# Local attention in a chain of six layers: the product of probabilities and values moved half a step later

## The chip, the cores and the metric

The kernel runs on one core of one Trainium2 chip. The metric is the device time of one execution in microseconds (us). The engines are named as the profile names them: PE is TensorE (with PEld for its weight loads), DVE is VectorE, ACT is ScalarE, POOL is GpSimd, and SP is SyncE, which here only issues DMA transfers. PSUM is spoken of in eight banks of 512 float32 columns, `bank(0)` to `bank(7)`.

## What is computed

Two sequences of 1024 tokens with 128 channels pass through a gated linear attention (phase one of the kernel), then through six layers of local attention and feed-forward (phase two), then a last normalisation (phase three). The change lies in phase two. One of its layers, cut to what matters:

```python
def attn_layer(x, Wqkv, qs, ksc, Wo):
    q, k, v = jnp.split(x @ Wqkv, 3, -1)          # 16 heads of 64
    q, k = l2norm(q) * qs, l2norm(k) * ksc
    q = q * cos * scale + rotate_half(q) * sin * scale
    k = k * cos * inv + rotate_half(k) * sin * inv
    # windows of 32 queries look at 64 keys: their own window and the one before
    sim = where(mask, -max, einsum('bhwie,bhwje->bhwij', bq, bk2) * 8)
    out = einsum('bhwij,bhwje->bhwie', softmax(sim), bv2)
    return out.reshape(b, n, 1024) @ Wo
def ffn_layer(x, g, bln, W1, b1, W2, b2):
    a, gate = jnp.split((layernorm(x) * g + bln) @ W1 + b1, 2, -1)   # 341 each
    return a * gelu(gate) @ W2 + b2
x = attn_layer(shift_tokens(x), ...) + x
x = ffn_layer(shift_tokens(x), ...) + x
```

## The kernel before

A tile is 128 tokens of one of the two sequences. A layer has 8 positions, each a pair of tiles (seq 0 and seq 1), so six layers make 48 pairs or 96 tiles, numbered through. Phase two is a pipeline written out by hand: each engine runs a function `step(a)` once for every tile `a`, in order, and inside it works on several tiles at once. `a.lag(n)` is the tile n steps older, `a.back(n)` the pair n pairs older. In the kernel before, one step does, for tile

- `a`: the projections of keys and queries (PE), their multiplication by the rotation tables out of PSUM (DVE, `turn_keys`, L1255, here called the k turn and the q turn), the squares for the norms (ACT, `squares`), and the halves added up (POOL, `add_turned`, `halve_squares`);
- `v = a.lag(2)`: the projection of the values into banks 0 and 1 (PE), their copy to `vn` (ACT, L1200), and two DMAs from `vn` to `vs` (`halo` and `shift`, SP), which give the keys of the window before;
- `m = a.lag(2)`: the scaling by the inverse norms (POOL, `normalise`, L848);
- `t = a.lag(3)`: the transposition of keys and queries into banks 5 and 6 (`turn_heads`), their copies (ACT, `keys_out`, `queries_out`), the scores into the same banks, the softmax (DVE maxima, differences, sums, reciprocals; ACT exponentials; the products `pn` by POOL for the first eight blocks, L898, and by DVE for the rest, L1403), the transposition of `pn` into banks 5 and 6 (PE, `probabilities`, L931) and its copy to `pT` (ACT, `probabilities`, L1146);
- `o = a.lag(4)`: the product of probabilities and values into banks 2 and 3 (PE, `values`, L983, 64 matmuls) and its copy to `oT` (ACT, `outputs`, L1117).

A step whose tile has seq 0 is called an even step below, one with seq 1 an odd step. Once a pair, other work joins. Even step: layernorm of pair `f = a.back(3)` (PE turns `xm` and `xn`, DVE, POOL), its hidden layer (PE, `hidden`, L945, eight matmuls) and the gelu (ACT, L1153). Odd step: the last, narrow chunk of the hidden layer and its gelu, the second linear layer (L1068), the product with `Wo` (`mix_heads`, L1074, 16 matmuls) into bank 4, the Newton chain for the inverse norms (DVE, `inverse_norms`) and the additions to the residual (`add_hidden`, `add_attention`).

Gelu and exponential need different tables of ACT, so two table loads are made in each pair. The compiler puts a load ahead of the first activation that needs it. The kernel has one tiny exponential on a tile `warm` (L1186, odd step), which draws the load of that table to a place ahead of the softmax.

Each engine takes its instructions strictly in the order of its `step`, and waits by semaphores. In the order of PE before: projection of k, `values(o)`, the last hidden chunk (odd step), turn of k and q heads, projection of q with two more turns in between, the turn of `xm` (even step), scores, projection of v, the second linear layer (odd step), the turn of `xn` (even step), `probabilities(t, 0)`, the hidden layer (even step), `probabilities(t, 1)`, `mix_heads` (odd step).

The weights of a layer are split in two parts for the projections at the layer's start: those of k and q between the last step of a layer and the first of the next (`round_kq` on ACT, `rest_of_kq` on DVE), those of v one pair later (`round_v`, `rest_of_v`).

Of the kernel before, what the change touches and what calls it, by code (L numbers as in the profile page):

```python
# [17 lines left out]
ALU = mybir.AluOpType  # L18
# [550 lines left out]
def phase_two(nc, stack, new_sem, new_sb, bank, env):  # L569
# [43 lines left out]
    warm = sb("warm", [P, 1])  # L613
# [38 lines left out]
    warmed = sem("warmed")  # L652
# [19 lines left out]
    def run(engine, step, round_kq=None, round_v=None):  # L672
# [65 lines left out]
    with nc.Block() as block:  # L738

        @block.sync  # L740
        def _(sp):
# [34 lines left out]
            for seq in range(2):  # L776
                shift(Tile(0, seq))
# [3 lines left out]
            load_rope(3, 1)  # L781
            sp.wait_ge(w_split, W_CHUNKS)
# [5 lines left out]
            def start_of_layer(l, more):  # L788
# [7 lines left out]
                pair_of_tiles(l * POS + 1, 1)  # L796
                sp.wait_ge(last_done, l * POS)
                load_w1(l)
                sp.wait_ge(y2_done, l * POS)
                load_w2(l)  # L800
# [5 lines left out]
            for pair in range((DEPTH - 1) * POS + 2, TILES // 2):  # L806
                pair_of_tiles(pair, pair % 2, pair + 3 < TILES // 2)
# [4 lines left out]
        def _(pool):  # L812
# [38 lines left out]
            def step(a):  # L851
# [11 lines left out]
                if m.live:  # L863
# [4 lines left out]
                    normalise(m, 1)  # L868
# [12 lines left out]
                if a.live:  # L881
                    pool.wait_ge(k_turned, a.index + 1)
                    add_turned(a, 0, k_sum)
                if nxt.live:
                    nc.gpsimd.tensor_tensor(lo[:, :], whole, hi[:, :].bitcast(F32),
                                            ALU.subtract).then_inc(x_split, 1)
                if a.live:
                    pool.wait_ge(k_squared, a.index * 2 + 2)
                    halve_squares(0, k_halved)
                    pool.wait_ge(q_squared, a.index * 2 + 2)  # L890
                    halve_squares(1, q_halved)
                if a.seq == 0 and f.live:
                    inverse_deviation(f)
                if t.live:
# [23 lines left out]
        def _(pe):  # L918
# [70 lines left out]
            def step(a):  # L989
                v, t, o = a.lag(2), a.lag(3), a.lag(4)  # L990
                w, f, g = a.back(2), a.back(3), a.back(3)
                first_half, second_half = a.seq == 0, a.seq == 1
                if a.live:
# [5 lines left out]
                    wait(pe, v_out, (a.index - 2) * 2)  # L999
                    for j in range(2):  # L1000
                        project(a, j, j).then_inc(k_done, 1)
                if o.live:

                    pe.wait_ge(v_shifted[o.seq], (o.pair + 1) * 16)
                    pe.wait_ge(q_squared, so_far(a) * 2)
                    pe.wait_ge(q_turned, so_far(a))
                    values(o, 0)
                    values(o, 1)
                if second_half and g.live:

                    pe.wait_ge(gelu_done, g.pair + 1)
                    columns = (slice(0, TWO), slice(TWO, 2 * TWO))
                    hidden(1, NCH - 1, LAST_BANK, columns[0])
                    hidden(0, NCH - 1, LAST_BANK, columns[1]).then_inc(last_done, 1)
                if t.live:
                    pe.wait_ge(k_hat, t.index * 2 + 1)
                    turn_heads(t, 0, 0).then_inc(tk_done, 1)
                    pe.wait_ge(q_hat, t.index * 2 + 1)
                    turn_heads(t, 1, 0).then_inc(tq_done, 1)

                def project_q(j):
                    if o.live:
                        pe.wait_ge(o_out, o.index * 2 + j + 1)
# [18 lines left out]
                if first_half and f.live:  # L1042
# [8 lines left out]
                    last.then_inc(ln_in, 1)  # L1051
                if t.live:
# [4 lines left out]
                if v.live:  # L1057
                    pe.wait_ge(w_split, (v.layer + 1) * W_CHUNKS)
                    pe.wait_ge(k_squared, so_far(a.lag(-1)) * 2)
                    pe.wait_ge(k_turned, so_far(a.lag(-1)))  # L1060
                    for half in range(2):
                        project(v, half, 4 + half).then_inc(v_done, 1)
                if second_half and g.live:
# [6 lines left out]
                    last.then_inc(y2_done, 1)  # L1070

# [7 lines left out]
                if first_half and f.live:  # L1079
                    pe.wait_ge(xn_ready, f.pair + 1)  # L1080
                    for b in range(2):
                        last = turn(bank(LN_BANK)[:, TWO + b * P:TWO + (b + 1) * P], xn[:, b, :])
                    last.then_inc(xn_turned, 1)
# [22 lines left out]
        def _(act):  # L1106
# [49 lines left out]
            def step(a):  # L1156
                v, t, o = a.lag(2), a.lag(3), a.lag(4)
# [429 lines left out]
```

## Time and profile before

| | |
|---|---|
| median of three runs | 2217.2 us (2216.13 to 2219.28) |
| the profiled execution | 2219.02 us, span 2216.7 us |
| PE, busy | 1785.8 us, 81% |
| PEld, busy | 1390.9 us, 63% |
| DVE, busy | 1543.7 us, 70% |
| ACT, busy | 1374.9 us, 62% |
| POOL, busy | 1463.6 us, 66% |
| mean granted clock of PE | 0.934 |

The span is that from the first to the last instruction. A busy PE is not PE at its peak, as matmuls are pipelined. Phase one takes the first 160 us, phase two goes from there to 2200 us, and phase three takes the last 16 us. Phase two is very regular: outside the first pairs and the starts of layers, pair after pair looks alike to a few hundredths of a microsecond, so one pair read closely stands for the phase.

### The profile page before, as it was taken

What the parts mean: (1) busy time and instruction counts of PE and PEld (TensorE: products, weight loads), DVE (VectorE), ACT (ScalarE), POOL (GpSimd) and SP (SyncE); (2) the same over time, 40 slices, a digit from 0 to 9 for tenths busy, and PEclk for the clock granted to TensorE, in tenths of its full rate; (3) what the DMA queues carried; (4) which work ended last, traced back from release to release, by engine and by line L of the source; (5) the groups of instructions that cost most, each with busy time, mean ns of one, the idle gap of its engine ahead of it and who ended that gap; (6) DMA issues with size and microseconds to landing.
All of it is one profiled execution on the core that took longest, in us unless ns stands there. A gap on an engine that the chain in (4) does not pass through costs nothing. (4 is left out here: it accounts for less than half of the span.)

```text
span 2216.7 us, 51057 instructions
## 1 busy us (share of the span) xinstructions
PE 1785.8 (81%) x18608; PEld 1390.9 (63%) x18608; DVE 1543.7 (70%) x2890; ACT 1374.9 (62%) x2438; POOL 1463.6 (66%) x1497
## 2 busy tenths in 40 slices
PE   6746888878888878888878888878888878888885
PEld 2234666766666656666657666656666667666663
DVE  5966677677676677677667677677677677677644
ACT  3024666666766766766766666666676666676762
POOL 3939767667767657767657767757767667667721
PEclk9967999999999999999999999999999999999997
DMA  4001110111111012110111110102110111110100
GB/s 116 0 5 51 32 32 26 29 32 63 42 31 31 24 33 63 42 31 24 31 32 64 42 31 24 31 23 73 39 34 24 31 29 38 42 31 24 30 28 20
DMA packets 48083, 78.91 MB, mean 36 GB/s; under 512 B 13428, under 2 KB 32258, under 8 KB 47810
## 3 DMA queue, kind: packets, MB, share of 16 engines
q1 hardware_dynamic: 47938, 76.94, 12.4%
q8 instruction: 96, 1.57, 0.3%
q14 instruction: 49, 0.40, 0.1%
HBM read 25.80 MB, written 1.05 MB: 12 GB/s over the span
## 5 line engine op out<-in xcount | busy, mean ns | idle before, releaser
L1255 DVE TENSOR_TENSOR kq<-PS,turn_tab 128x1024 f32<-128x1024 f32 x192 | 235.2, 1225 | 435.9 <-PE PS L928 417.1
L848 POOL TENSOR_TENSOR kq<-kq,inv 128x512 f32<-128x512 f32 x384 | 396.7, 1065 | 144.2 <-DVE inv L1281 144.2
L841 POOL TENSOR_TENSOR sqr<-sqr 128x512 f32<-128x512 f32 x192 | 244.8, 1277 | 160.5 <-ACT sqr L1112 160.4
L1146 ACT ACTIVATE pT<-PS 64x512 f32<-64x512 f32 x384 | 227.8, 593 | 156.0 <-PE PS L931 151.5
L835 POOL TENSOR_TENSOR kq<-kq,kq_sin 128x512 f32<-128x512 f32 x192 | 244.2, 1272 | 106.9 <-DVE kq_sin L1255 102.5
L926 PE MATMUL PS<-w_hi,x_hi 128*128 128x512 f32 x576 | 271.0, 470 | 48.7 <-DVE w_lo L1422 29.5
L931 PE MATMUL PS<-ident,pn 128*128 128x128 f32 x768 | 138.7, 310 | 183.0 <-POOL pn L898 136.7
L1117 ACT ACTIVATE o_T<-PS 128x512 f32<-128x512 f32 x192 | 109.7, 601 | 259.5 <-PE PS L983 259.5
L836 POOL TENSOR_TENSOR kq<-kq,kq_sin 128x512 f32<-128x512 f32 x192 | 244.3, 1272 | 0.0
L931 PEld LDWEIGHTS PS<-ident,pn 128*128 128x128 f32 x768 | 96.7, 156 | 233.1 <-POOL pn L898 167.6
L1112 ACT ACTIVATE sqr<-PS 128x512 f32<-128x512 f32 x384 | 208.8, 596 | 50.4 <-DVE kq_sin L1255 47.9
L898 POOL TENSOR_TENSOR pn<-ex,er 128x512 f32<-128x512 f32 x96 | 100.0, 1042 | 202.4 <-DVE er L1309 202.4
L1255 DVE TENSOR_TENSOR kq_sin<-PS,turn_tab 128x1024 f32<-128x1024 f32 x192 | 233.3, 1215 | 0.0
L928 PE MATMUL PS<-w_hi,x_lo 128*128 128x512 f32 x576 | 232.6, 404 | 0.0
L927 PE MATMUL PS<-w_lo,x_hi 128*128 128x512 f32 x576 | 232.6, 404 | 0.0
L1131 ACT ACTIVATE qbd<-PS 64x512 f32<-64x512 f32 x384 | 226.8, 591 | 2.8 <-PE PS L931 0.6
L957 PEld LDWEIGHTS PS<-kT,qbd 128*64 128x64 f32 x6144 | 194.7, 138 | 43.7 <-issue 43.7
L957 PE MATMUL PS<-kT,qbd 128*64 128x64 f32 x6144 | 221.2, 225 | 0.0
L931 PE MATMUL PS<-ident,kq 128*128 128x128 f32 x1536 | 217.7, 274 | 2.6 <-ACT qbd L1131 1.4
L945 PE MATMUL PS<-xnT,w 128*128 128x256 f32 (+1 forms) x576 | 202.7, 507 | 4.6 <-ACT ge L1153 2.0
L931 PEld LDWEIGHTS PS<-ident,kq 128*128 128x128 f32 x1536 | 181.3, 141 | 39.7 <-issue 4.6
L983 PE MATMUL PS<-pT,vs 128*64 128x64 f32 x3072 | 195.6, 229 | 0.7 <-ACT pT L1146 0.7
(139 smaller groups left out, 3813.4 us busy)
## 6 DMA issues: line engine op xcount, KB each, us to landing
vs<-vn SPq DMA_DIRECT2D x96, 384.0 KB, 3.4
vs<-vn SPq DMA_DIRECT2D x94, 128.0 KB, 2.3
wkq<-in_Wqkv SPq DMA_DIRECT2D x12, 512.0 KB, 5.1
rope_in<-in_rope SPq DMA_DIRECT2D x48, 128.0 KB, 3.1
w_v<-in_Wqkv SPq DMA_DIRECT2D x6, 512.0 KB, 6.7
w_o<-in_Wo SPq DMA_DIRECT2D x6, 512.0 KB, 4.3
w<-in_W SPq DMA_DIRECT2D x6, 341.0 KB, 4.7
X<-in_x SPq DMA_DIRECT2D x2, 512.0 KB, 5.0
```

The costliest lines, as they stand in the source:

```text
L835: nc.gpsimd.tensor_tensor(whole[:, :, 0:HALF], whole[:, :, 0:HALF], sines[:, :, HALF:DH], ALU.add)
L836: nc.gpsimd.tensor_tensor(whole[:, :, HALF:DH], whole[:, :, HALF:DH], sines[:, :, 0:HALF], ALU.add).then_inc(done, 1)
L841: nc.gpsimd.tensor_tensor(part[:, :, 0:HALF], part[:, :, 0:HALF], part[:, :, HALF:DH], ALU.add).then_inc(done, 1)
L848: nc.gpsimd.tensor_tensor(part, part, by.unsqueeze(2).to_broadcast([P, 8, DH]), ALU.mult).then_inc(hat, 1)
L926: nc.tensor.matmul(bank(b), hi, w_hi[:, columns], start=True, stop=False)
L927: nc.tensor.matmul(bank(b), hi, w_lo[:, columns], start=False, stop=False)
L928: return nc.tensor.matmul(bank(b), lo, w_hi[:, columns], start=False, stop=True)
L931: return nc.tensor.transpose(dst, src, ident[:, :])
L957: last = nc.tensor.matmul(bank(S_BANK + half)[rows:rows + 64, block_at * KEYS:(block_at + 1) * KEYS], qbd[:, h2, win].rearrange("p a i -> ...
L1131: last = nc.scalar.activation(qbd[rows, 4 * j:4 * j + 4, :, half, :], bank(T_BANKS[1])[rows, :].rearrange("p (h w i) -> p h w i", w=WINDOW ...
L1146: last = nc.scalar.activation(pT[rows, 4 * half:4 * half + 4, :, wi, :], bank(S_BANK + half)[rows, :].rearrange("p (g h i) -> p g h i", h= ...
L1255: return nc.vector.tensor_tensor(dst, src, wide(turn_tab[a.par][:, n, c, :]), ALU.mult)
```

## The change

- `values(o)` moves on PE from just behind the projection of k to a place behind the projection of v (and behind the second linear layer in an odd step), ahead of `probabilities(t, 0)`. In an even step the turn of `xn` stands between its two halves. Its copies `outputs(o)` move on ACT from the head of the step to a place behind the copies of the values.
- The last hidden chunk moves on PE from ahead of the head turns to just ahead of the scores, and its gelu on ACT from ahead of `keys_out` to behind the second `queries_out`.
- The values are projected for tile `t = a.lag(3)`, not `a.lag(2)`. `halo` and `shift` follow on SP. `round_v` and `rest_of_v` move one step later, from between a pair of steps to between an even and an odd step.
- POOL's step is put in a new order: half of `normalise`, then `add_turned` for k and both `halve_squares`, then the splitting of x and `pn`, then the other half of `normalise`.
- A tiny gelu on a second column of `warm` draws the gelu table load to a place right behind the second exponential of an even step.
- The head turns on PE now wait for the copies of the previous tile's `pT` out of banks 5 and 6 (`pt_out`), which `values` did before.
- The rotation tables are loaded one pair further ahead, and the loads of W1 and W2 are issued between the two tiles of a pair.

```diff
@@ run(engine, step, round_kq, round_v): first_pairs
             both(l * POS, 0)
+            step(Tile(l * POS + 1, 0, 1))
             if round_v is not None:
                 round_v(l)
-            both(l * POS + 1, 1)
+            step(Tile(l * POS + 1, 1, 1))
@@ SP
-            def pair_of_tiles(pair, par, rope_too=True):
+            def pair_of_tiles(pair, par, rope_too=True, between=None):
                 for seq in range(2):
                     halo(Tile(pair, seq, par))
                     shift(Tile(pair, seq, par))
+                    if seq == 0 and between is not None:
+                        between()
                 if rope_too:
-                    sp.wait_ge(tab_ready, pair + 2)
-                    load_rope(pair + 3, 1 - par)
+                    sp.wait_ge(tab_ready, pair + 3)
+                    load_rope(pair + 4, par)
...
@@ POOL
                     normalise(m, 0)
-                    normalise(m, 1)
+                if a.live:
+                    pool.wait_ge(k_turned, a.index + 1)
+                    add_turned(a, 0, k_sum)
+                    pool.wait_ge(k_squared, a.index * 2 + 2)
+                    halve_squares(0, k_halved)
+                    pool.wait_ge(q_squared, a.index * 2 + 2)
+                    halve_squares(1, q_halved)
+                if a.seq == 0 and f.live:
+                    inverse_deviation(f)
                 if nxt.live:
...
                                             ALU.mult).then_inc(x_rounded, 1)
                     pool.wait_ge(x_rounded, nxt.index + 1)
-                if a.live:
-                    pool.wait_ge(k_turned, a.index + 1)
-                    add_turned(a, 0, k_sum)
-                if nxt.live:
-                    nc.gpsimd.tensor_tensor(lo[:, :], whole, hi[:, :].bitcast(F32),
-                                            ALU.subtract).then_inc(x_split, 1)
-                if a.live:
-                    pool.wait_ge(k_squared, a.index * 2 + 2)
-                    halve_squares(0, k_halved)
-                    pool.wait_ge(q_squared, a.index * 2 + 2)
-                    halve_squares(1, q_halved)
-                if a.seq == 0 and f.live:
-                    inverse_deviation(f)
                 if t.live:
...
+                elif m.live:
+                    normalise(m, 1)
+                if nxt.live:
+                    nc.gpsimd.tensor_tensor(lo[:, :], whole, hi[:, :].bitcast(F32),
+                                            ALU.subtract).then_inc(x_split, 1)
+                if m.live and t.live:
+                    normalise(m, 1)
@@ PE
-                    wait(pe, v_out, (a.index - 2) * 2)
+                    wait(pe, v_out, (a.index - 3) * 2)
                     for j in range(2):
                         project(a, j, j).then_inc(k_done, 1)
-                if o.live:
-
-                    pe.wait_ge(v_shifted[o.seq], (o.pair + 1) * 16)
-                    pe.wait_ge(q_squared, so_far(a) * 2)
-                    pe.wait_ge(q_turned, so_far(a))
-                    values(o, 0)
-                    values(o, 1)
-                if second_half and g.live:
-
-                    pe.wait_ge(gelu_done, g.pair + 1)
-                    columns = (slice(0, TWO), slice(TWO, 2 * TWO))
-                    hidden(1, NCH - 1, LAST_BANK, columns[0])
-                    hidden(0, NCH - 1, LAST_BANK, columns[1]).then_inc(last_done, 1)
                 if t.live:
                     pe.wait_ge(k_hat, t.index * 2 + 1)
+                    wait(pe, pt_out, t.index * 2 - 1)
                     turn_heads(t, 0, 0).then_inc(tk_done, 1)
                     pe.wait_ge(q_hat, t.index * 2 + 1)
+                    wait(pe, pt_out, t.index * 2)
                     turn_heads(t, 1, 0).then_inc(tq_done, 1)
 
                 def project_q(j):
-                    if o.live:
-                        pe.wait_ge(o_out, o.index * 2 + j + 1)
+                    wait(pe, o_out, o.index * 2 + j - 1)
...
+                if second_half and g.live:
+
+                    pe.wait_ge(gelu_done, g.pair + 1)
+                    columns = (slice(0, TWO), slice(TWO, 2 * TWO))
+                    hidden(1, NCH - 1, LAST_BANK, columns[0])
+                    hidden(0, NCH - 1, LAST_BANK, columns[1]).then_inc(last_done, 1)
                 if t.live:
                     pe.wait_ge(tk_out, t.index * 2 + 2)
                     scores(t, 0)
...
-                        project(v, half, 4 + half).then_inc(v_done, 1)
+                        project(t, half, 4 + half).then_inc(v_done, 1)
...
                     last.then_inc(y2_done, 1)
+                if o.live:
+
+                    pe.wait_ge(v_shifted[o.seq], (o.pair + 1) * 16)
+                    pe.wait_ge(q_squared, so_far(a.lag(-1)) * 2)
+                    pe.wait_ge(q_turned, so_far(a.lag(-1)))
+                    values(o, 0)
+                if first_half and f.live:
+                    pe.wait_ge(xn_ready, f.pair + 1)
+                    for b in range(2):
+                        last = turn(bank(LN_BANK)[:, TWO + b * P:TWO + (b + 1) * P], xn[:, b, :])
+                    last.then_inc(xn_turned, 1)
+                if o.live:
+                    values(o, 1)
...
@@ ACT
-                if o.live:
-                    if o.seq == 0:
-                        wait(act, wo_done, o.pair)
-                    outputs(o, 0)
-                    outputs(o, 1)
-                if a.seq == 1 and g.live:
-                    act.wait_ge(last_done, g.pair + 1)
-                    gelu(g, NCH - 1, LAST_BANK, slice(0, TWO)).then_inc(gelu_last_done, 1)
...
                     keys_out(t, 1)
                     queries_out(t, 1)
+                if a.seq == 1 and g.live:
+                    act.wait_ge(last_done, g.pair + 1)
+                    gelu(g, NCH - 1, LAST_BANK, slice(0, TWO)).then_inc(gelu_last_done, 1)
                 if a.live:
                     act.wait_ge(q_turned, a.index + 1)
...
                     exponential(t, 1)
-                if v.live:
-                    wait(act, v_halo[v.seq], v.pair * 16)
+                if a.seq == 0 and f.live:
+                    wait(act, gelu_warmed, f.pair)
+                    nc.scalar.activation(warm[:, 1:2], warm[:, 1:2], ACT.Gelu, scale=0.0).then_inc(gelu_warmed, 1)
+                if t.live:
+                    wait(act, v_halo[t.seq], t.pair * 16)
                     for half in range(2):
...
                     act.wait_ge(s_done, t.index * 2 + 2)
+                if o.live:
+                    if o.seq == 0:
+                        wait(act, wo_done, o.pair)
+                    outputs(o, 0)
+                    outputs(o, 1)
+                if t.live:
+                    nc.scalar.activation(kT[t.seq][:, :, 0:WIN], kT[t.seq][:, :, P:P + WIN], ACT.Copy,
+                                         scale=col(first, t.lag(-2).pos)).then_inc(k_halo, 1)
                     wait(act, pv_done, t.index * 2)
                     probabilities(t, 0)
-                    nc.scalar.activation(kT[t.seq][:, :, 0:WIN], kT[t.seq][:, :, P:P + WIN], ACT.Copy,
-                                         scale=col(first, t.lag(-2).pos)).then_inc(k_halo, 1)
                     probabilities(t, 1)
```

## Rows read from the trace of the kernel before

**Rows 1.** Busy time in one stretch of a pair's length.

```profile
core 0: us, PE busy (x) PEld busy (x) DVE busy (x) ACT busy (x) POOL busy (x), PEclk, DMA share, GB/s
1286.00:1327.00 41.00, 34.58 (x384) 27.55 (x383) 28.67 (x54) 27.60 (x50) 28.45 (x31) 0.96 0.11 30
```

**Rows 2.** Timeline of DVE: the same instruction in two odd steps running.

```profile
start us, us, engine line op out<-in xcount [idle before <-releaser]
1284.95 1.21 DVE L1410 TENSOR_REDUCE ss<-sqr 128x32 f32<-128x1024 f32 x1
...
1325.89 1.21 DVE L1410 TENSOR_REDUCE ss<-sqr 128x32 f32<-128x1024 f32 x1
```

**Rows 3.** Timeline of PE, even step.

```profile
1288.86 0.59 PE L926 MATMUL PS<-w_hi,x_hi 128*128 128x512 f32 x1
...
1290.53 0.34 PE L983 MATMUL PS<-pT,vs 128*64 128x64 f32 x4
...
1292.55 1.09 PE L931 MATMUL PS<-ident,kq 128*128 128x128 f32 x8
...
1295.08 0.39 PE L928 MATMUL PS<-w_hi,x_lo 128*128 128x512 f32 x1
...
1296.71 0.39 PE L950 MATMUL PS<-masks,ident 128*128 x1 [0.59 <-ACT kT L1123]
...
1302.20 0.44 PE L931 MATMUL PS<-ident,xn 128*128 128x128 f32 x2 [1.02 <-DVE xn L1326]
1304.23 0.66 PE L931 MATMUL PS<-ident,pn 128*128 128x128 f32 x4 [1.60 <-POOL pn L898]
```

**Rows 4.** Timeline of PE, the odd step that follows.

```profile
1308.50 0.47 PE L926 MATMUL PS<-w_hi,x_hi 128*128 128x512 f32 x1
...
1310.06 0.34 PE L983 MATMUL PS<-pT,vs 128*64 128x64 f32 x4
...
1313.12 1.04 PE L931 MATMUL PS<-ident,kq 128*128 128x128 f32 x8
...
1315.61 0.40 PE L928 MATMUL PS<-w_hi,x_lo 128*128 128x512 f32 x1
...
1317.31 0.39 PE L950 MATMUL PS<-masks,ident 128*128 x1 [0.87 <-ACT kT L1123]
...
1324.30 0.66 PE L931 MATMUL PS<-ident,pn 128*128 128x128 f32 x4 [1.23 <-POOL pn L898]
1326.03 0.65 PE L931 MATMUL PS<-ident,pn 128*128 128x128 f32 x4 [1.07 <-DVE pn L1403]
```

**Rows 5.** Timeline of DVE, both steps.

```profile
1289.63 0.86 DVE L1336 TENSOR_TENSOR xm<-PS,XS 64x256 f32<-64x256 f32 x2
...
1295.51 1.23 DVE L1255 TENSOR_TENSOR kq<-PS,turn_tab 128x1024 f32<-128x1024 f32 x1 [2.34 <-PE PS L928]
...
1316.04 1.23 DVE L1255 TENSOR_TENSOR kq<-PS,turn_tab 128x1024 f32<-128x1024 f32 x1 [3.34 <-PE PS L928]
```

**Rows 6.** Timeline of ACT, from the even step into the odd one.

```profile
1303.89 1.07 ACT L1200 ACTIVATE vn<-PS 128x512 f32<-128x512 f32 x2
...
1306.23 0.51 ACT L1206 ACTIVATE kT<-kT,first 128x256 f32<-128x256 f32 x1
1308.78 1.20 ACT L1146 ACTIVATE pT<-PS 64x512 f32<-64x512 f32 x2 [2.04 <-PE PS L931]
1310.00 1.28 ACT L1153 ACT_TABLE_LOAD   x1
1311.29 0.84 ACT L1153 ACTIVATE ge<-PS,b_all 128x256 f32<-128x256 f32 x2
...
1313.84 0.60 ACT L1123 ACTIVATE kT<-PS 128x512 f32<-128x512 f32 x1
...
1316.99 1.20 ACT L1131 ACTIVATE qbd<-PS 64x512 f32<-64x512 f32 x2
```

**Rows 7.** DMA issues of the whole run: size, us to landing.

```profile
vs<-vn SPq DMA_DIRECT2D x96, 384.0 KB, 3.4
```

**Rows 8.** Timeline of ACT and DVE: splitting the v weights in one layer.

```profile
1164.88 1.15 ACT L1217 ACTIVATE w_hi<-w_v 128x512 fp32r<-128x512 f32 x2
...
1167.84 2.32 DVE L1422 TENSOR_TENSOR w_lo<-w_v,w_hi 128x512 fp32r<-128x512 f32 x2
```

More of the change, by code:

```diff
@@ L612, in phase_two @@
     pn = sb("pn", [P, BLOCKS, KEYS])
-    warm = sb("warm", [P, 1])
+    warm = sb("warm", [P, 2])
     oT = sb("o_T", [P, PAIRS, 2, P])
@@ L651, in phase_two @@
     pv_done, o_out = sem("pv_done"), sem("o_out")
-    warmed = sem("warmed")
+    warmed, gelu_warmed = sem("warmed"), sem("gelu_warmed")
     wo_done = sem("wo_done")
@@ L775, in _ @@
             load_rope(1, 1)
-            for seq in range(2):
-                shift(Tile(0, seq))
             sp.wait_ge(tab_ready, 1)
@@ L781, in _ @@
             load_rope(3, 1)
+            for seq in range(2):
+                shift(Tile(0, seq))
+            sp.wait_ge(tab_ready, 3)
+            load_rope(4, 0)
             sp.wait_ge(w_split, W_CHUNKS)
@@ L795, in start_of_layer, with load_hidden @@
                     load_wv(l + 1)
[L796 to L800, printed above, removed]
+                def load_hidden():
+                    sp.wait_ge(last_done, l * POS)
+                    load_w1(l)
+                    sp.wait_ge(y2_done, l * POS)
+                    load_w2(l)
+                pair_of_tiles(l * POS + 1, 1, between=load_hidden)
             with nc.sync.Fori(1, DEPTH - 1) as l:
@@ L806, in _ @@
             for pair in range((DEPTH - 1) * POS + 2, TILES // 2):
-                pair_of_tiles(pair, pair % 2, pair + 3 < TILES // 2)
+                pair_of_tiles(pair, pair % 2, pair + 4 < TILES // 2)
         INIT = 8
@@ L989, in step @@
             def step(a):
-                v, t, o = a.lag(2), a.lag(3), a.lag(4)
+                t, o = a.lag(3), a.lag(4)
                 w, f, g = a.back(2), a.back(3), a.back(3)
@@ L1056, in step @@
                     scores(t, 1)
-                if v.live:
-                    pe.wait_ge(w_split, (v.layer + 1) * W_CHUNKS)
+                if t.live:
+                    pe.wait_ge(w_split, (t.layer + 1) * W_CHUNKS)
                     pe.wait_ge(k_squared, so_far(a.lag(-1)) * 2)
@@ L1077, in mix_heads @@
                     return last
[L1079 to L1083, printed above, removed]
                 if t.live:
@@ L1156, in step @@
             def step(a):
[L1157 removed]
+                t, o = a.lag(3), a.lag(4)
                 f, g = a.back(3), a.back(3)
[L1159 to L1166 removed]
                 if t.live:
@@ L1185, in step @@
                     wait(act, warmed, t.pair)
-                    nc.scalar.activation(warm[:, :], warm[:, :], ACT.Exp, scale=0.0).then_inc(warmed, 1)
+                    nc.scalar.activation(warm[:, 0:1], warm[:, 0:1], ACT.Exp, scale=0.0).then_inc(warmed, 1)
                 if t.live:
@@ L1195, in step @@
                     exponential(t, 1)
[L1196 to L1197 removed]
+                if a.seq == 0 and f.live:
[3 more added lines that the diff above has]
+                    wait(act, v_halo[t.seq], t.pair * 16)
                     for half in range(2):
[L1199 to L1200 removed]
+                        act.wait_ge(v_done, t.index * 2 + half + 1)
+                        nc.scalar.activation(vn[t.seq][:, half * BANK:(half + 1) * BANK], bank(half),
                                              ACT.Copy).then_inc(v_out, 1)
+                    act.wait_ge(s_done, t.index * 2 + 2)
+                if o.live:
[3 more added lines that the diff above has]
+                    outputs(o, 1)
                 if t.live:
[L1203 removed]
+                    nc.scalar.activation(kT[t.seq][:, :, 0:WIN], kT[t.seq][:, :, P:P + WIN], ACT.Copy,
+                                         scale=col(first, t.lag(-2).pos)).then_inc(k_halo, 1)
                     wait(act, pv_done, t.index * 2)
                     probabilities(t, 0)
[L1206 to L1207 removed]
                     probabilities(t, 1)
```

4 lines of the change are left out of this document (removed).

## The prediction

> **What bounds the kernel now.** The table of busy shares comes first: PE leads with 81%, no engine is full. The timeline of one pair in the middle of a layer then shows what fills the rest. The same DVE instruction stands 40.94 us apart in two odd steps running [rows 2]; 48 pairs of that length are 1965 of the 2040 us of phase two, so the question is what sets this 40.94.
>
> Over one pair PE is busy 34.58 us at a granted clock of 0.96 [rows 1], so it is nearly always at the upper of its two levels, 2.4 GHz. Its idle gaps are six: 0.59, 1.02 and 1.60 in the even step [rows 3], 0.87, 1.23 and 1.07 in the odd one [rows 4]. They sum to 6.38, and 34.58 + 6.38 = 40.96 is the pair. Each gap ends on ACT, DVE or POOL. But DVE idles too, and mostly in one place: ahead of the q turn, 2.34 and 3.34 us, released by PE's last q projection [rows 5]. So PE waits for the softmax, and the softmax of the same step waits for PE. They hand one token back and forth:
> - even step: PE from the k projection at 1288.86 to the end of the q projection at 1295.48, 6.62 us; DVE, ACT and POOL until `pn` is there at 1304.23, 8.75; PE to the next step at 1308.50, 4.27 [rows 3, 4];
> - odd step: PE 1308.50 to 1316.01, 7.51; softmax to 1326.03, 10.02 [rows 4]; PE to the next even step, the remaining 3.77.
>
> Sum 40.94. Whatever is taken out of PE's stretch ahead of the q turn shortens the pair, if the rest follows; whatever is put into the gaps at the end costs nothing while it fits.
>
> **Removed from the path.** In the even step `values` takes PE from 1290.53 to 1292.55, 2.02 us, between the k projection and the head turns [rows 3]. In the odd step it and the last hidden chunk take 1310.06 to 1313.12, 3.06 us [rows 4]. At most 5.08 us a pair can be won.
>
> **Even step, new order** (times from its start). k projection to 1.67; head turns, q projections and turns without `values`: the q projection ends at 6.62 - 2.02 = 4.6, about 4.8 with the wait for the first copies of ACT. DVE's k turn runs from about 1.9 to 4.3 (two instructions of 1.23, overlapping by a tenth), so the q turn starts at 4.85 instead of 6.65. DVE is then almost gapless. ACT copies the first heads at 2.35 to 4.0, squares k once the k turn is done, 4.3 to 5.4, then copies the second heads, the keys to 5.9, the queries to 6.9. The scores need those keys: 6.05 instead of 7.85 (1296.71 - 1288.86), a gain of 1.8. So 0.2 of the 2.02 is given back to ACT. Behind the scores the projection of v ends at 10.3. The softmax, moved by 1.8, brings `xn` at 11.5 and `pn` at 13.55. In between PE does the first half of `values` (10.3 to 11.3), turns `xn` (11.55 to 12.0) and does the second half (to 13.0): it fits in the two gaps of 1.02 and 1.60. On POOL the new order puts `pn` right after the squares and x splitting; POOL is free at 11.1 and needed at 12.5. Step length 17.85 instead of 19.64.
>
> **Odd step.** Here the seam counts. ACT's queue after the even step's second exponential (ends at 13.35) is new: table load 1.28 and its tiny gelu 0.1 to 0.2, v copies 1.07, `outputs` (two copies of the same shape, 1.07), key halo 0.51, `pT` twice 1.20, gelu 0.84 [rows 6]. This ends at 20.6, or 2.75 into the odd step, without a gap. PE's new wait for `pT`, the copy of both halves, ends at 1.9 into the step, when PE wants it at 2.1. ACT then copies the first keys by 3.35, so PE's next turn stands at 3.5 instead of 3.3. The q turn starts at 5.05 instead of 7.54. ACT's run from first keys to second queries took 4.35 before (1313.84 to 1318.19) [rows 6] and takes that again, to 7.1; then the late gelu to 7.55; DVE does the last gated product and starts the maxima at 8.5, where it started them at 10.99. The rest follows 2.5 earlier: `pn` of DVE at 15.0 instead of 17.5. PE meanwhile has the scores (6.2 to 9.0), v (to 10.4), the second linear layer (10.5 to 12.0) and `values` (to 14.05), then the first turn of `pn` (to 14.55): it fits. `mix_heads` needs the copies `outputs` of this very step, at 14.8, and gets its slot at 15.5. Step length 18.85 instead of 21.3.
>
> DVE at the next seam: its chain from the reduction `ss` through the Newton chain to the addition's end takes 5.54 (1284.95 to 1290.49) [rows 2, 5]; it starts at 14.9 and ends 1.6 into the even step, and the k projection is ready at 1.9. Just in time.
>
> **Sum.** 1.8 + 2.45 = 4.2 us a pair; PE's gaps shrink from 6.38 to 2.2. This is a schedule in which four engines hand over with tenths to spare, so I take 0.3 off for slips, 3.9. The first pairs have no tile at `t` and `o` yet and the last steps no projections: 46 pairs count. 46 x 3.9 = 179 us.
>
> Against it stands the v weights' splitting, once a layer, six times. It was put where DVE had slack ahead of a q turn that PE delayed; now it lies between an even and an odd step, where ACT is late. ACT rounds only after its gelu, 1.15 us, to 3.9; DVE's 2.32 us of subtraction [rows 8] wait for that chunk by chunk and end near 5.2, and the k turn, queued behind them, starts there instead of at 1.9. The squares of k, on ACT, wait for it, and the second keys and queries behind them: the maxima come 2.7 later. 6 x 2.7 = 16 us.
>
> The other edits I cost at nothing. The shifted values land 3.4 us after issue [rows 7], about 12 us ahead of the `values` that now need them only late in the next step; the rotation tables and W1, W2 have most of a step or more. Without that cover a late `shift` would cost its lateness once a step. The number of table loads stays two a pair. POOL's queue ends at 0.6 into the odd step with `add_turned`, before the k turn there is done.
>
> 2219.0 (the profiled execution) - 179 + 16 = 2056. The median was 1.8 below the profiled time, so 2055.
>
> A row and a rule on the table load: the load takes 1.28 us and the gelu starts 0.01 us after it, the `pT` copies end 0.02 ahead of it [rows 6]; nothing more is paid. The Trainium skill, page "ScalarE: Activation LUTs", section "What ACT_TABLE_LOAD costs", has 1283 ns for the load, as here, and a drain of about 1380 ns with it. By the row the new ACT queue is 7.3 us long, by the page 8.7, which would make the sum about 2119.
>
> **The rivals.**
> - *ACT's queue is longer than summed.* From the even step's exponential to the odd step's it has no gap, and each tenth added shows in both steps' hand-overs. If it were 1.4 us longer (an imprecise wait for `xn`, or for `outputs`), 46 x 1.4 = 64 us of gain go: 2119. For it: the tight 0.2 us at the `pT` wait. Against: all its durations are from rows.
> - *More than forecast.* ACT and the weights hide: 46 x 5.08 = 234, minus 16: 2001. Against it: the squares and the copies of the second heads have a fixed order.
> - *Slower.* The new wait of PE for `pT` at the head turns of the odd step stands ahead of the q projections, and so of everything. ACT now has a table load (1.28) and `outputs` (1.07) ahead of `pT`, and `outputs` itself can wait for PE. With the 16 us of the weights it decides from the point where the copies of `pT` come 3.6 us later than 1.9 into the step (46 x 3.9 = 179 won, 46 x 3.6 = 166 and 16 lost). At 5 us the time is 2055 + 46 x 5 = 2285. Against it: the second half of `values` ends at 13.0 and ACT comes to its copy at about 16.
> - *The time stays.* No engine's work shrinks, only the order. The pair would stay at 40.94 if something else with that period stood behind the path, and the time at 2217. Against it: the longest busy time of an engine in a pair is 34.58 [rows 1]. By the Trainium skill, page "Perfetto Trace Analysis", section "Identifying the Most-Contended Engine", the engine with the highest occupancy is the one to relieve, and PE is not relieved here.
>
> **How the numbers follow.** Forecast 0.62 (own range 2025 to 2085), ACT longer 0.2, more 0.08, slower 0.07, the same 0.03. The range runs from 2015 to 2125, which takes in the longer ACT queue and leaves the ends of the others out. A difference under 0.2% (4.4 us) could not be told from none here. Faster 0.9, same 0.03, slower 0.07.
>
> **What would show it.** In the profile after, the pair of DVE's `ss` should be 37 us apart; `values` should lie between the v projection and the turns of `pn`; DVE's idle time ahead of the q turn should fall to under 1 us a step; ACT should run without a gap from the second exponential to the next step's; the step with the v weights should be 2 to 3 us longer than its neighbours. I am wrong if PE stands at the head turns for `pT`, if `mix_heads` waits for `outputs`, or if the k turn waits for DVE's own Newton chain.

## The result, and the profile after

| | before | after |
|---|---|---|
| median of four runs | 2216.84 us | 2004.66 us (2002.12 to 2007.68) |
| ratio | | 0.9042, 95% interval 0.9026 to 0.9058 |
| span of the profiled execution | 2216.7 us | 2000.3 us |

The change takes 212 us, 9.6%. The forecast was 2055, a gain of 162, and its range began at 2015: the direction was right, the size was not, and the time lies below the range.

The busy times show that nothing was saved by doing less. This is part 1 of the page after:

```profile
PE 1715.0 (86%) x18608; PEld 1330.4 (67%) x18608; DVE 1536.5 (77%) x2890; ACT 1349.0 (67%) x2486; POOL 1457.2 (73%) x1497
```

PE has the same 18608 matmuls as before, in 71 us less of busy time. The stretch of one pair says why (columns as in [rows 1]):

```profile
1148.00:1184.05 36.05, 33.15 (x385) 26.43 (x384) 28.64 (x54) 26.99 (x51) 28.46 (x31) 1.00 0.12 34
```

The granted clock of PE is 1.00, where it was 0.96 [rows 1]. The timeline of DVE, the same instruction as in [rows 2], near the ends of an odd, an even and an odd step:

```profile
1130.43 1.21 DVE L1425 TENSOR_REDUCE ss<-sqr 128x32 f32<-128x1024 f32 x1
1149.08 1.21 DVE L1425 TENSOR_REDUCE ss<-sqr 128x32 f32<-128x1024 f32 x1
1166.32 1.21 DVE L1425 TENSOR_REDUCE ss<-sqr 128x32 f32<-128x1024 f32 x1
```

A pair lasts 35.9 to 36.2 us by turns. Timeline of PE, the rows that answer to [rows 3] and [rows 4]: the start of an even step, then the odd step that follows and the even one after it:

```profile
1134.33 0.59 PE L936 MATMUL PS<-w_hi,x_hi 128*128 128x512 f32 x1
...
1149.81 0.60 PE L941 MATMUL PS<-ident,pn 128*128 128x128 f32 x4
1150.16 0.48 PE L936 MATMUL PS<-w_hi,x_hi 128*128 128x512 f32 x1
...
1152.45 0.66 PE L941 MATMUL PS<-ident,kq 128*128 128x128 f32 x4 [0.65 <-ACT pT L1158]
1153.76 0.63 PE L941 MATMUL PS<-ident,kq 128*128 128x128 f32 x4 [0.65 <-ACT pT L1158]
...
1166.46 0.66 PE L941 MATMUL PS<-ident,pn 128*128 128x128 f32 x4 [0.25 <-DVE pn L1418]
1166.95 3.62 PE L1091 MATMUL PS<-o_T,w_o 128*128 128x256 f32 x16
1170.22 0.59 PE L936 MATMUL PS<-w_hi,x_hi 128*128 128x512 f32 x1
...
1176.32 0.39 PE L960 MATMUL PS<-masks,ident 128*128 x1 [0.99 <-ACT kT L1135]
...
1183.56 0.66 PE L941 MATMUL PS<-ident,pn 128*128 128x128 f32 x4 [0.24 <-POOL pn L901]
1184.05 1.89 PE L955 MATMUL PS<-xnT,w 128*128 128x256 f32 x8
1185.78 0.60 PE L941 MATMUL PS<-ident,pn 128*128 128x128 f32 x4
```

The even step is 15.9 us on PE (1170.22 to 1186.13, the next k projection), the odd one 20.1 (1150.16 to 1170.22). The gaps of 1.60 and 1.07 us ahead of the turns of `pn` have shrunk to a quarter of a microsecond, and those of 1.23 and 1.02 are gone. The hidden layer takes 1.89 us. Before, the same eight matmuls took 3.57 us. The window around them:

```profile
1304.70:1308.10 3.40, 3.40 (x11) 2.58 (x10) 2.02 (x3) 1.96 (x4) 3.40 (x5) 0.51 0.39 116
```

The granted clock is 0.51, the lower level of 1.2 GHz. The stretch follows two gaps, of 1.02 and 1.60 us [rows 3], with only short turns of `xn` and `pn` behind each. I had read the 3.4 us from the start of the layer to the next instruction and taken them for its price. In the first pair of steps of each layer but the first, the trace before has the same eight matmuls in 1.89 us; in nearly all other pairs they took 2.9 to 3.6 us. So the pairs of the kernel before were less alike than I had written: in eight of them the lower clock fell on `mix_heads` too (4.5 to 4.8 us for 3.62), which made the pair about 1 us longer.

Two new waits of PE have come, 0.65 us each, for `pT`. ACT shows what stands behind them. Its timeline from the even step's table load to the odd step's exponential:

```profile
1147.49 1.28 ACT L1205 ACT_TABLE_LOAD   x1
1148.79 0.20 ACT L1205 ACTIVATE warm<-warm 128x1 f32<-128x1 f32 x1
1148.89 1.07 ACT L1210 ACTIVATE vn<-PS 128x512 f32<-128x512 f32 x2
1149.85 1.09 ACT L1129 ACTIVATE o_T<-PS 128x512 f32<-128x512 f32 x2
1150.80 0.53 ACT L1219 ACTIVATE kT<-kT,first 128x256 f32<-128x256 f32 x1
1151.20 2.41 ACT L1158 ACTIVATE pT<-PS 64x512 f32<-64x512 f32 x4
1153.64 0.84 ACT L1165 ACTIVATE ge<-PS,b_all 128x256 f32<-128x256 f32 x2
1154.37 0.60 ACT L1135 ACTIVATE kT<-PS 128x512 f32<-128x512 f32 x1
...
1161.59 0.62 ACT L1152 ACTIVATE ex<-ex 128x512 f32<-128x512 f32 x1
```

There is no idle time from the table load to the first keys, as forecast, and the load costs its 1.28 us and nothing behind it: the tiny gelu starts 0.02 us after it. But the queue is shorter than its durations' sum. From the copies of the values to the first keys it takes 5.48 us (1148.89 to 1154.37), where 1.07 + 1.07 + 0.51 + 2.40 + 0.84 = 5.89 was my sum: most activations start about a tenth before the one ahead of them ends (the gelu behind `pT` does not).

### The profile page after: what moved, and what is told of

Read it like the earlier page. It is cut to its first block and busy times, and to the rows that moved or that the text cites. A ratio compares the mean times of both kernels' runs of the same rounds, so it can differ in the third digit from the quotient of the medians.

```text
span 2000.3 us, 51383 instructions
## 1 busy us (share of the span) xinstructions
PE 1715.0 (86%) x18608; PEld 1330.4 (67%) x18608; DVE 1536.5 (77%) x2890; ACT 1349.0 (67%) x2486; POOL 1457.2 (73%) x1497
## 5 line engine op out<-in xcount | busy, mean ns | idle before, releaser
L856 POOL TENSOR_TENSOR kq<-kq,inv 128x512 f32<-128x512 f32 x384 | 393.9, 1047 | 36.7 <-DVE inv L1296 36.6
L941 PE MATMUL PS<-ident,kq 128*128 128x128 f32 x1536 | 231.6, 279 | 70.1 <-ACT pT L1158 61.9
L1135 ACT ACTIVATE kT<-PS 128x512 f32<-128x512 f32 x192 | 115.5, 602 | 189.7 <-PE PS L941 189.6
L993 PE MATMUL PS<-pT,vn 128*64 128x64 f32 x3072 | 187.8, 223 | 0.0
L993 PEld LDWEIGHTS PS<-pT,vs 128*64 128x64 f32 x3072 | 156.0, 138 | 41.6 <-issue 41.6
L1091 PE MATMUL PS<-o_T,w_o 128*128 128x256 f32 x768 | 173.8, 379 | 0.8 <-ACT o_T L1129 0.8
```

Source lines behind the costliest of these rows:

```text
L856: nc.gpsimd.tensor_tensor(part, part, by.unsqueeze(2).to_broadcast([P, 8, DH]), ALU.mult).then_inc(hat, 1)
L941: return nc.tensor.transpose(dst, src, ident[:, :])
L993: last = nc.tensor.matmul(out[:, :, parity, :], val[:, h * DH:(h + 1) * DH], pT[:, 2 * (h // 4) + parity, h % 4, :, :], start=True, stop=T ...
```

## The experiments

All are variants of the kernel before or after. Spare work writes to places that nobody reads. "The seam" is the passage from the even step to the odd one, and "the key halo" is ACT's copy of a window of keys from one tile to the next (L1219). The length of a pair is read from the starts of DVE's `ss`, as above.

**The clock alone: the gaps of the even step filled.** The kernel before, plus

```diff
+                if first_half and f.live and a.live:
+                    fill(a, 4)      # x_hi, w_hi into bank 4, 512 columns each
                 if first_half and f.live:
                     pe.wait_ge(xn_ready, f.pair + 1)
...
+                if first_half and f.live and a.live:
+                    fill(a, 5)
```

> The kernel before, with nine spare matmuls of 512 columns in each even step (four ahead of the turn of xn, five behind it, into bank 4, which nobody reads before the hidden layer overwrites it). They fill PE's gaps of 1.02 and 1.60 us and change no order. Theory of the clock: those gaps lower the granted clock, so the eight matmuls of the hidden layer, 2.9 to 3.6 us in most pairs and 1.89 in the first pair of each layer, all take 1.89; about 1.4 us in some 43 pairs, 60 us less: 2157. Rival, that order alone counts: the hidden layer may change, the time stays at 2217 or rises a little.

Measured: 2195.9 us, ratio 0.9903 (0.9887 to 0.992). The hidden layer took 1.89 us in all pairs but those at the very end, so the first half of the theory held. The time fell by 21 us and not by 60. Four windows of that run, of one odd step and the start of the next even one:

```profile
1226.00:1231.00 5.00, 4.40 (x73) 3.55 (x74) 4.93 (x9) 4.57 (x8) 2.55 (x2) 1.00 0.02 5
1231.00:1236.00 5.00, 2.70 (x16) 1.96 (x15) 4.60 (x9) 3.17 (x6) 3.50 (x4) 1.00 0.32 86
1236.00:1241.00 5.00, 5.00 (x17) 4.04 (x16) 3.13 (x13) 1.28 (x3) 1.88 (x3) 0.66 0.41 123
1241.00:1246.00 5.00, 5.00 (x82) 4.21 (x81) 3.20 (x4) 1.97 (x4) 3.97 (x5) 1.00 0.07 16
```

The clock now falls behind the gaps of the odd step (PE is busy 2.70 of 5 us there), and `mix_heads` pays: 5.31 us for 3.62 here, 4.6 us or more in 36 of the pairs.

**The gaps of both steps filled.** As above, with `fill(a, 4)` behind the second linear layer and again between the two turns of `pn` in the odd step.

```diff
                     last.then_inc(y2_done, 1)
+                    if a.live:
+                        fill(a, 4)
...
+                if second_half and g.live and a.live:
+                    fill(a, 4)
                 if t.live:
                     probabilities(t, 1)
```

> The kernel before with spare matmuls in the gaps of both steps: four and five in the even one as in the run with the even gaps alone, and four behind the second linear layer and four between the two turns of pn in the odd one. With the even gaps filled, the hidden layer ran at 1.89 us, but mix_heads of the odd steps went from 3.62 to 5.31: the low clock had moved. Theory: with all gaps filled it finds no place; hidden layer 1.89, mix_heads 3.62, granted clock 1.00, and the 60 us of the hidden layer come out: 2157. Rival, that spare work in the gaps costs as much as the clock gives: 2195 or more.

Measured: 2156.76 us, ratio 0.9726 (0.971 to 0.9742). A stretch of 41 us of it:

```profile
1250.00:1291.00 41.00, 37.74 (x402) 29.58 (x401) 29.22 (x56) 27.68 (x50) 29.10 (x32) 1.00 0.12 31
```

The granted clock is 1.00 and the 60 us are there: in the kernel before, work that computes nothing made it 2.7% faster. That the number came out to the microsecond is luck. Most pairs are 39.0 to 39.3 us long, 1.7 less than before and more than the sum had; about ten are 40.3 to 40.8, with an idle time of 0.6 to 0.8 us ahead of the k projection, at the full clock, for which the trace names no cause. Between this kernel and the changed one, both at a clock of 1.00 in the pairs, lie 2156.8 - 2004.7 = 152 us. That is what the reordering is worth without the clock, apart from those ten pairs.

**What the quick hidden layer is worth after the change.** The changed kernel, plus

```diff
+                if first_half and f.live and a.live:
+                    for _ in range(7):
+                        nc.tensor.matmul(bank(GATE_BANK), x_hi..., w_hi[:, 0:BANK], start=True, stop=True)
                 if first_half and f.live:
                     pe.wait_ge(w1_in, ...)      # hidden layer
```

> The changed kernel with seven spare matmuls of 512 columns, about 1.6 us of PE, in each even step ahead of the hidden layer. Theory, that ACT's queue sets the seam: PE has 1.3 us of waiting for pT in the next step, so only 0.3 us a pair comes through: 2019. Rival, that PE's path sets it and the quick hidden layer is worth its full 1.6 us: 46 x 1.6 = 74 more: 2079.

Measured: 2007.81 us, ratio 0.9053 (0.9038 to 0.9068), 3 above the changed kernel. The 1.6 us vanish in PE's two waits for `pT`, which are gone; the pair stays at 36.0. PE is not the bound at this seam. (The run makes PE's work longer and leaves the clock high; it stands for a slow hidden layer only in its length.)

**One more copy on ACT.**

```diff
                     act.wait_ge(s_done, t.index * 2 + 2)
+                if a.seq == 0 and t.live:
+                    nc.scalar.activation(spare, ident (four times over), ACT.Copy)
                 if o.live:
```

> The changed kernel with one spare copy of 512 columns on ACT, about 0.5 to 0.6 us, in each even step behind the copies of the values. Theory, that ACT's queue sets the seam: nearly all of it comes through, 46 x 0.55 = 25: 2030. Rival, that PE or DVE sets it: 2005 to 2010.

Measured: 2055.47 us, ratio 0.9271 (0.9255 to 0.9286): 51 more, twice what was expected. Where the clock holds, the time from the even `ss` to the odd one is 17.6 to 17.9 us for 17.1 to 17.3, so the copy comes through. But PE's first wait for `pT` has grown from 0.5 to 0.8 us to 1.0 to 1.3, and in about 20 pairs the clock falls behind it. Two windows of such a pair:

```profile
1290.00:1295.00 5.00, 3.07 (x15) 2.23 (x14) 2.36 (x2) 4.91 (x10) 5.00 (x6) 0.81 0.41 111
1295.00:1300.00 5.00, 5.00 (x57) 3.81 (x57) 3.09 (x5) 4.03 (x9) 1.75 (x2) 0.85 0.00 0
```

There the same stretch takes 18.9. That ACT sets the seam is confirmed; the second half of the loss is the clock.

**Values late in the even step.** Both halves behind `probabilities(t, 0)` in even steps, and taken out where they stood:

```diff
                 if t.live:
                     probabilities(t, 0)
+                if o.live and first_half:
+                    values(o, 0)
+                    values(o, 1)
```

> The changed kernel, with both halves of values in the even steps behind the first turn of pn, so that PE's gaps ahead of it are empty again. Theory of the clock: the hidden layer goes back to about 3.4 us. 2.0 + 1.6 us on PE less 1.3 of its waiting for pT is 2.3 a pair: 2110. Rival, that the clock has nothing to do with those gaps: hidden layer 1.89, 0.7 us a pair: 2037.

Measured: 2092.59 us, ratio 0.9439 (0.9423 to 0.9454): 88 more than the changed kernel, 1.9 a pair, between the two. The clock fell (mean over the run 0.933 against 0.966), but it fell on `values` itself, whose matmuls now average 0.25 us for 0.22; the hidden layer took 1.99 us mostly. The theory had the fall of the clock right and its place wrong.

**Even outputs on DVE.** With the key halo of ACT moved behind `pT` as well:

```diff
@@ ACT
-                if o.live:
-                    if o.seq == 0:
-                        wait(act, wo_done, o.pair)
+                if o.live and o.seq == 1:
                     outputs(o, 0)
                     outputs(o, 1)
@@ DVE, behind ss
+                if first_half and o.live:
+                    wait(dve, wo_done, o.pair)
+                    for half in range(2):
+                        dve.wait_ge(pv_done, o.index * 2 + half + 1)
+                        nc.vector.tensor_copy(oT[...], bank(2 + half)...).then_inc(o_out, 1)
```

> The changed kernel with the two outputs copies of the even steps on DVE, behind its reduction ss, where DVE idles 1.72 us, and the key halo behind both pT copies. Theory, that ACT's queue sets the seam: 0.95 us a pair off the queue and 0.5 more ahead of pT: 46 x 0.95 = 44 or a little more: 1960. Rival, that ACT's queue is not the bound: 2005, or more where DVE is late for the k turn.

Measured: 1965.7 us, ratio 0.8866 (0.8851 to 0.888): 39 less than the changed kernel. Two things were moved here; the next two runs take them apart.

**The key halo behind `pT`, alone.**

```diff
-                    nc.scalar.activation(kT[t.seq][:, :, 0:WIN], kT[t.seq][:, :, P:P + WIN], ACT.Copy, ...)
...
                     probabilities(t, 0)
                     probabilities(t, 1)
+                    nc.scalar.activation(kT[t.seq][:, :, 0:WIN], kT[t.seq][:, :, P:P + WIN], ACT.Copy, ...)
```

> The changed kernel with the key halo copy of ACT behind both pT copies, not ahead of them. ACT's queue keeps its length, only pT comes 0.4 us earlier. Theory, that the copies of the keys behind the gelu set the seam, as the run without the early table load suggests: within 5 us of the changed kernel. Rival, that PE's wait for pT sets it: 46 x 0.4 = 18 less: 1986.

Measured: 2011.68 us, ratio 0.9068 (0.9053 to 0.9083); the changed kernel again beside it, with no edit:

> The changed kernel itself once more, beside three variants of it on the same chip: 2002 to 2008.

2003.9 us, ratio 0.9032 (0.9017 to 0.9047). The halo costs 8 us behind `pT`. From the copies of the values to the first keys ACT takes 5.61 us and not 5.48, as the halo overlaps with less there.

**Even outputs on DVE, the halo where it was.** The edit on DVE and ACT from above, without the other.

ACT's wait for the scores now stands ahead of its copies of the values:

```diff
+                    act.wait_ge(s_done, t.index * 2 + 2)
                     wait(act, v_halo[t.seq], t.pair * 16)
...
                                              ACT.Copy).then_inc(v_out, 1)
-                    act.wait_ge(s_done, t.index * 2 + 2)
```

> The changed kernel with the even outputs copies on DVE, and the key halo where the change has it, ahead of pT. Theory, that the seam is the sum of ACT's gapless queue and nothing else: the copies take 0.95 us off it, 46 x 0.95 = 44, and the 8 us that the key halo costs behind pT are not paid: 1958. Rival, that the earlier variant's gain came from the key halo's place: 2004 less the little, 1995.

Measured: 1965.31 us, ratio 0.8858 (0.8843 to 0.8873), the fastest here. The pair is 35.05 us for 36.03: 0.98, as ACT's queue is 0.95 shorter. 46 x 0.98 would be 45; 39 came. The other 6 lie at the starts of layers, and the clock is in them. From the last odd `ss` of a layer to the next even one it takes 26.1 to 27.1 us for 25.7 (layers three to five), and in three layers the step with the v weights takes 20.5 us where in the two others it takes 19.0. In one of the three the scores run at the lower clock; the changed kernel has 1.00 at the same place:

```profile
1361.00:1364.00 3.00, 3.00 (x37) 2.66 (x33) 2.40 (x4) 2.19 (x4) 1.26 (x1) 0.59 0.00 0
1385.00:1388.00 3.00, 3.00 (x42) 2.57 (x37) 2.93 (x6) 2.67 (x6) 1.84 (x3) 1.00 0.00 0
```

The first window is of this run, the second of the changed kernel. Here the scores come behind a wait of 1.82 us, in the changed kernel behind one of 1.49.

**No early gelu table load.** The changed kernel without the tiny gelu (three lines less on ACT).

```diff
-                if a.seq == 0 and f.live:
-                    wait(act, gelu_warmed, f.pair)
-                    nc.scalar.activation(warm[:, 1:2], warm[:, 1:2], ACT.Gelu, scale=0.0).then_inc(gelu_warmed, 1)
```

> The changed kernel without the tiny gelu that draws the table load ahead of the copies of the values: the load is back right ahead of the gelu. It stays inside ACT's gapless queue either way. Theory: pT comes 1.4 us earlier, but the copies of the keys, behind the gelu, do not, and the second head turn waits for those: 2000 to 2005. Rival, that PE's wait for pT is what sets the seam: 46 x 1.3 = 60 less: 1945. Rival, that drawing the load forward was worth something: above 2010.

Measured: 1998.24 us, ratio 0.9015 (0.9 to 0.903): 6 less. The wait for `pT` is gone, PE waits for the keys in its place (1.4 us a pair), and the pair is 35.8 us for 36.0, the queue without the tiny gelu. This part of the change cost a little.

**No early load, with the outputs on DVE and the halo last.** The three lines above taken from the kernel with even outputs on DVE and the halo behind `pT`.

> The variant with the even outputs copies on DVE and the key halo last (1966), and without the tiny gelu (6 us less by itself, the saved activation and the earlier pT). Theory: the two add: 1960. Rival, that with a shorter ACT queue PE or DVE is the bound already: 1966.

Measured: 2000.15 us, ratio 0.9015 (0.9 to 0.903): 34 slower than with the load drawn forward (1965.7). Neither theory was right. Its timeline of ACT:

```profile
1220.98 1.19 ACT L1158 ACTIVATE pT<-PS 64x512 f32<-64x512 f32 x2
1223.07 1.20 ACT L1158 ACTIVATE pT<-PS 64x512 f32<-64x512 f32 x2 [0.89 <-PE PS L941]
1224.29 0.51 ACT L1217 ACTIVATE kT<-kT,first 128x256 f32<-128x256 f32 x1
1224.81 1.28 ACT L1165 ACT_TABLE_LOAD   x1
1226.11 0.84 ACT L1165 ACTIVATE ge<-PS,b_all 128x256 f32<-128x256 f32 x2
```

ACT is so early now that it waits 0.89 us for PE's second turn of `pn`, and does the load behind that wait. Drawn forward, the load fills it: in the kernel with the load drawn forward ACT has no idle time there, and the pair is 35.2 us for 35.8.

**The last hidden chunk back ahead of the head turns**, and its gelu at the head of ACT's step:

```diff
@@ PE, behind the k projection
                         project(a, j, j).then_inc(k_done, 1)
+                if second_half and g.live:
+                    pe.wait_ge(gelu_done, g.pair + 1)
+                    hidden(1, NCH - 1, LAST_BANK, columns[0])
+                    hidden(0, NCH - 1, LAST_BANK, columns[1]).then_inc(last_done, 1)
@@ ACT, ahead of the key halo
+                if a.seq == 1 and g.live:
+                    act.wait_ge(last_done, g.pair + 1)
+                    gelu(g, NCH - 1, LAST_BANK, slice(0, TWO)).then_inc(gelu_last_done, 1)
```

Both blocks are taken out where they stood.

> The changed kernel with the last hidden chunk back ahead of the head turns on PE and its gelu back at the head of ACT's step. PE must then wait for the gelu of the other chunks, which ends 4.3 us into the odd step, before it turns heads that ACT needs next: the q turn comes 2 to 2.5 us later. Theory: 46 x 2.2 = 101: 2105. Rival, that only the 0.9 us of the chunk count and fall into PE's wait for pT: 2005.

Measured: 2116.18 us, ratio 0.955 (0.952 to 0.9581). The waits of PE for the gelu, from the view of waits (total, times, longest):

```profile
PE PS L955 <- ACT ge L1165: 130.6, 47, 4.2
```

In the changed kernel PE's waits there are about 4 us in total. Half of the gain of 212 hangs on this little move. Not all of it is the wait: where the clock holds, the pair is 37.6 to 37.9 us for 36.0, some 80 us in all. In about 20 pairs the clock falls behind the wait (0.61 from 1172 to 1175 us, in the head turns and q projections) and takes 1.5 us more, the other 30.

**POOL's `normalise` in one piece again.**

```diff
                     normalise(m, 0)
+                    normalise(m, 1)
...
-                elif m.live:
-                    normalise(m, 1)
...
-                if m.live and t.live:
-                    normalise(m, 1)
```

> The changed kernel with both halves of normalise on POOL in one piece at the head of the step, as before the change. POOL is 2 us later with add_turned and the halved squares. In the even step it had 0.4 us of waiting ahead of x_hi, and the layernorm's variance waits behind it, so xn, the second exponential and ACT's queue move by 0.4 to 0.7: 46 x 0.55 = 25: 2030. Rival, that POOL's order is free: 2005.

Measured: 2006.68 us, ratio 0.9043 (0.9028 to 0.9059). That is 2 or 3 us over the changed kernel: splitting `normalise` is nearly free of effect.

## Why the prediction was wrong in size

- **What bounds the kernel** held: a token handed between PE and the softmax. Work taken from ahead of the q turn shortened the pair: the last hidden chunk put back costs 112 us. No run puts `values` alone back, so its own share is not shown.
- **The even step** held up to `pn`. Scores 6.10 us after the start, forecast 6.05; the q turn at 4.49, forecast 4.85; `pn` turned at 13.34, forecast 13.55. Then I added the hidden layer at 3.4 us, its time at the lower clock, and had the step at 17.85; it was 15.9. That `values` in the gaps would end the low clock, I did not see.
- **The odd step** was forecast at 18.85 and took 20.1. Starting 1.9 earlier, it ran into ACT's queue. The two errors belong together and nearly cancel: the run with spare matmuls shows that 1.6 us more of PE at the hidden layer cost only 3 us in all. So the missed clock after the change is not why the forecast was too slow.
- **The sum is where it failed.** The term that was mis-sized is the saving per pair: 3.9 us said, 4.8 measured (40.83, the mean of neighbouring pairs before, to 36.03). 46 x 0.9 is 41 of the 50 us. It has two parts. My schedule had a pair of 17.85 + 18.85 = 36.7 us; in the trace the pair from 1134.33 to 1170.22 is 35.9. Of the 0.8, 0.4 is the stretch from the copies of the values to the first keys, where I added durations of activations that overlap (5.89 for 5.48). 0.2 lies ahead of it in the even step (the second exponential ends 13.14 us after the start, forecast 13.35), 0.2 between those keys and PE's last turn of `pn` (12.25 forecast, 12.09 measured), 0.1 in `mix_heads`. (The mean pair after is 0.1 longer than this one, and my 40.94 was 0.1 above the mean before, so 0.6 of it counts over the run.) The other part is the 0.3 a pair that I took off "for slips", without a row for it: no slip came. The rest of the 50 us are 2 from the v weights and about 8 from the eight pairs before in which `mix_heads` ran at the lower clock. The changed kernel has none such, and I had not counted them.
- **The v weights** were nearly right: forecast 2.7 us a layer; from the even `ss` to the odd one it takes 19.67 us with them for 17.28, so 2.4.
- **Hidden things** were hidden: the table load stayed gapless, and the 1.4 us that the longer of my two sums of ACT's queue put behind it did not come. Putting `normalise` back in one piece cost 3 us; the rest of POOL's new order and the loads moved on SP have no run of their own, but the trace shows no wait of PE for a DMA in a pair.
- **Rivals.** "ACT's queue is longer" had the right place and the wrong sign: it was shorter. One of my signs of being wrong, PE standing at the head turns for `pT`, appeared (0.65 us twice) with a time that was better than forecast. "DVE idles under 1 us ahead of the q turn" holds into even steps (0.19), not odd ones (2.11). "More than forecast", 2001 at a chance of 0.08, gave nearly the time, but by luck: its mechanism, squares and key copies that hide, did not occur, and the clock and the overlaps were outside it. "The time stays" is out: not one of PE's 18608 matmuls was taken away, and the time fell by 9.6%.

On the clock, the window before had 0.51 in the hidden layer after gaps of 1.02 and 1.60 us, and the run with all gaps filled had 1.00 over 41 us. What the low clock costs came from pairs of runs: 60 us before; after the change, 1.6 us of PE at the same place cost 3. The Trainium skill, page "TensorE: Matmul & The Clock Gate", section "What's actually happening", says that activity releases the throttle and idleness brings it back. The traces agree: the clock fell behind gaps and was full where they were filled.

## What to carry to other kernels

Before pricing an instruction that stays, look at the granted clock in its stretch and for the same instruction elsewhere in the trace: a long matmul may be a short one that pays for a gap ahead of it, and filling one gap can move the payment to the next (here it kept 39 of 60 us). Sum an in-order queue by the distance of its starts, not by its durations. And an instruction without inputs, such as a table load, is worth placing where its engine will wait anyway (34 us here); where the engine never waits, its place brings nothing, and the tiny instruction that draws it there cost 6 us.

## What the runs showed of the hardware

- The low clock moved in a way I had not expected: with the even gaps filled it went from the hidden layer to `mix_heads` (5.31 us for 3.62, window 0.66), with one copy more on ACT to the q projections (windows 0.81 and 0.85), with the last hidden chunk ahead of the head turns to these (0.61), with `values` late to `values`, with the outputs on DVE in three layers to the scores (0.59). With all gaps filled it was gone from the pairs.
- Spare matmuls in otherwise idle gaps, 17 a pair, made a kernel 60 us faster.
- Back-to-back activations mostly start about 0.1 us before the one ahead ends (two copies of 0.6 us in 1.07), and the overlap depends on the neighbour (the gelu starts 0.03 us after `pT` ends): the key halo cost 0.13 us more between `pT` and gelu than between the outputs and `pT`.
- A table load of ACT took 1.28 us, and the activation behind it started 0.02 us later.
